# Mixture of experts: the down products as three float32r products of split operands

## The edit

The down product becomes three float32r products as well: high activations by high weights, high activations by the weights' rest, and the activations' rest by high weights. A unit's 8 down matmuls become 24 of 128 columns. For each unit ScalarE copies the activations to float32r (`high`), GpSimd subtracts that copy (`low`); for each expert GpSimd also splits the down weights. The matmuls of a unit wait for the high part, and the last eight of them for the rest too. GpSimd's split of the next expert's weights stands behind the first `low` of an expert; VectorE's product waits for `low` of two units before instead of the down product, and the load of an expert's weights waits for splits instead of down products.

```diff
--- before.py
+++ after.py
@@ -870,13 +870,14 @@
         def _(sp):
 
             for e in range(WRING, EXPERTS):
-                sp.wait_ge(m.s_down_unit, BATCH * FCH * (e - WRING + 1))
+                sp.wait_ge(m.s_w_lo, e - WRING + 1)
+                sp.wait_ge(m.s_wd_lo, e - WRING + 1)
                 load_expert(sp, m, d, layer, e)
 
         @block.gpsimd
         def _(pool):
 
-            for e in range(EXPERTS):
+            def split(e):
                 w = e % WRING
                 if e >= WRING:
                     pool.wait_ge(m.s_expert[w], 3 * 16)
@@ -885,6 +886,24 @@
                     pool.tensor_copy(m.w_hi[:, w, :], m.wgu[:, w, :]).then_inc(m.s_w_hi, 1)
                 pool.wait_ge(m.s_w_hi, e + 1)
                 pool.tensor_tensor(m.w_lo[:, w, :], m.wgu[:, w, :], m.w_hi[:, w, :].bitcast(F32), ALU.subtract).then_inc(m.s_w_lo, 1)
+                if e >= 2:
+                    pool.wait_ge(m.s_down_unit, BATCH * FCH * (e - 1))
+                pool.tensor_copy(m.wd_hi[:, e % 2, :, :], m.wd[:, w, :, :]).then_inc(m.s_wd_hi, 1)
+                pool.wait_ge(m.s_wd_hi, e + 1)
+                pool.tensor_tensor(m.wd_lo[:, e % 2, :, :], m.wd[:, w, :, :], m.wd_hi[:, e % 2, :, :].bitcast(F32), ALU.subtract).then_inc(m.s_wd_lo, 1)
+
+            def low(i):
+                pool.wait_ge(m.s_a_hi, i + 1)
+                if i >= 2:
+                    pool.wait_ge(m.s_down_unit, i - 1)
+                pool.tensor_tensor(m.act_lo[i % 2], m.act_in[i % 2], m.act_hi[i % 2].bitcast(F32), ALU.subtract).then_inc(m.s_a_lo, 1)
+
+            split(0)
+            for e in range(EXPERTS):
+                for k in range(BATCH * FCH):
+                    if k == 1 and e + 1 < EXPERTS:
+                        split(e + 1)
+                    low(e * BATCH * FCH + k)
 
         @block.vector
         def _(dve):
@@ -892,7 +911,7 @@
                 dve.wait_ge(m.s_silu, i + 1)
                 dve.wait_ge(m.s_up, i + 1)
                 if i >= 2:
-                    dve.wait_ge(m.s_down_unit, i - 1)
+                    dve.wait_ge(m.s_a_lo, i - 1)
                 dve.tensor_tensor(m.act_in[i % 2][:, :], m.up_bank[:, :], m.silu[i % 2][:, :], ALU.mult).then_inc(m.s_gated, 1)
 
             for b in range(BATCH):
@@ -984,6 +1003,12 @@
                     act.wait_ge(m.s_gated, i - 1)
                 act.activation(m.silu[i % 2][:, :], m.gate_bank[:, :], ACT.Silu).then_inc(m.s_silu, 1)
 
+            def high(i):
+                act.wait_ge(m.s_gated, i + 1)
+                if i >= 2:
+                    act.wait_ge(m.s_down_unit, i - 1)
+                act.copy(m.act_hi[i % 2], m.act_in[i % 2]).then_inc(m.s_a_hi, 1)
+
             for b in range(BATCH):
                 act.wait_ge(m.s_norm_v, 3 * b + 2)
                 act.activation(m.stat[:, 1, b, :], m.stat[:, 0, b, :], ACT.Ln, bias=m.eps[:, 0:1], scale=1.0 / C).then_inc(m.s_norm_a, 1)
@@ -998,12 +1023,15 @@
                     act.wait_ge(m.s_hT, i + 1)
 
                     act.copy(m.h_hi[:, t], m.h[:, t]).then_inc(m.s_h_hi, 1)
+            high(0)
             silu(1)
 
             act.wait_ge(m.s_pick, 2)
             act.activation(m.pick[:, 1, :, :], m.pick[:, 0, :, :], ACT.Exp).then_inc(m.s_routed, 1)
             for i in range(2, parts):
+                high(i - 1)
                 silu(i)
+            high(parts - 1)
 
         @block.tensor
         def _(pe):
@@ -1050,15 +1078,21 @@
             def down(i):
 
                 n, f = divmod(i, FCH)
-                pe.wait_ge(m.s_gated, i + 1)
+                pe.wait_ge(m.s_a_hi, i + 1)
+                pe.wait_ge(m.s_wd_lo, n // BATCH + 1)
                 if f == 0 and n == 1:
                     pe.wait_ge(m.s_pick, 2)
                 if f == 0 and n >= 2:
                     pe.wait_ge(m.s_weighed, TT * (n - 1))
+                w = n // BATCH % 2
                 for tt in range(TT):
-                    mm = pe.matmul(m.down_bank[n % 2][:, tt * C:(tt + 1) * C], m.act_in[i % 2][:, tt * P:(tt + 1) * P],
-                                   m.wd[:, n // BATCH % WRING, f, :], start=(f == 0 and tt % 4 == 0), stop=(f == FCH - 1),
-                                   skip_group_check=True)
+                    for y, weight in enumerate((m.wd_hi, m.wd_lo)):
+                        pe.matmul(m.down_bank[n % 2][:, tt * C:(tt + 1) * C], m.act_hi[i % 2][:, tt * P:(tt + 1) * P], weight[:, w, f, :],
+                                  start=(f == 0 and tt % 4 == 0 and y == 0), stop=False, skip_group_check=True)
+                pe.wait_ge(m.s_a_lo, i + 1)
+                for tt in range(TT):
+                    mm = pe.matmul(m.down_bank[n % 2][:, tt * C:(tt + 1) * C], m.act_lo[i % 2][:, tt * P:(tt + 1) * P], m.wd_hi[:, w, f, :],
+                                   start=False, stop=(f == FCH - 1), skip_group_check=True)
                 mm.then_inc(m.s_down_unit, 1)
 
             turn(0)
@@ -1080,10 +1114,12 @@
     parts = [room[:, i * HALF:(i + 1) * HALF] for i in range(2 * Q_RING)]
     m.q_hi, m.q_lo = parts[0::2], parts[1::2]
     m.w_hi, m.w_lo = (room[:, i * WRING * 2 * FF:(i + 1) * WRING * 2 * FF].rearrange("p (w n) -> p w n", w=WRING) for i in range(2))
+    query_rest = room[:, 2 * WRING * 2 * FF:]
     room = m.sb("key_room", [P, 4 * K_RING * HALF], F32R)
     parts = [room[:, i * 2 * HALF:(i + 1) * 2 * HALF].rearrange("p (g t) -> p g t", g=2) for i in range(2 * K_RING)]
     m.k_hi, m.k_lo = parts[0::2], parts[1::2]
     m.h_hi, m.h_lo = (room[:, i * BATCH * T:(i + 1) * BATCH * T] for i in range(2))
+    key_rest = room[:, 2 * BATCH * T:]
     m.shift = [m.sb(f"shift{i}", [P, HALF], F32R) for i in range(SHIFTS)]
     m.shift_one = m.sb("shift_one", [P, P], F32R)
     m.values = [m.sb(f"values{i}", [P, 4, NKV * HD]) for i in range(K_RING)]
@@ -1101,6 +1137,10 @@
     m.normal = m.moe
     m.h = flat[:, 4 * T:6 * T]
     m.act_in = [m.probs[1 + i][:, :, :].rearrange("p k n -> p (k n)") for i in range(2)]
+    m.act_hi = [query_rest, key_rest[:, 0:T]]
+    m.act_lo = [key_rest[:, T:2 * T], m.sb("act_lo", [P, T], F32R)[:, :]]
+    rest = m.sb("down_split", [P, 2 * 2 * FCH * C], F32R)
+    m.wd_hi, m.wd_lo = (rest[:, i * 2 * FCH * C:(i + 1) * 2 * FCH * C].rearrange("p (w j c) -> p w j c", w=2, c=C) for i in range(2))
     m.x, m.square = m.sb("x", [P, BATCH, TT, C]), m.sb("square", [P, TT, C])
     m.recip, m.outT = m.sb("recip", [P, HALF]), m.sb("outT", [C, HALF])
     m.maxima = [m.sb(f"maxima{i}", [P, 2, 4]) for i in range(2)]
...
```

More of the change, by code:

```diff
@@ L1597, in semaphores @@
     m.s_up = m.sem("up")
+    m.s_wd_hi = m.sem("wd_hi")
+    m.s_wd_lo = m.sem("wd_lo")
+    m.s_a_hi = m.sem("a_hi")
+    m.s_a_lo = m.sem("a_lo")
     m.s_gated = m.sem("gated")
```

## What the kernel has to compute

```python
def _moe(x, wr, wg, wu, wd):
    logits = x @ wr
    probs = jax.nn.softmax(logits, axis=-1)
    topv, topi = jax.lax.top_k(probs, K)
    topv = topv / jnp.sum(topv, axis=-1, keepdims=True)
    comb = jnp.sum(jax.nn.one_hot(topi, E, dtype=x.dtype) * topv[..., None], axis=-2)
    out = jnp.zeros_like(x)
    for e in range(E):
        h = jax.nn.silu(x @ wg[e]) * (x @ wu[e])
        out = out + comb[..., e:e + 1] * (h @ wd[e])
    return out
...
for l in range(L):
    x = jnp.clip(x + _attention(_rms(x, ln1_w[l]), ...), -100.0, 100.0)
    x = jnp.clip(x + _moe(_rms(x, ln2_w[l]), ...), -100.0, 100.0)
```

## Baseline

| | before |
|---|---|
| median of 3 runs | 3602.8 us (3594.08 to 3604.77) |
| profiled execution | 3599.52 us, span 3597.8 us |
| TensorE matmul (PE) busy | 3028.2 us, 84% |
| TensorE weight load (PEld) busy | 1653.9 us, 46% |
| VectorE (DVE) busy | 2295.9 us, 64% |
| ScalarE (ACT) busy | 1613.4 us, 45% |
| GpSimd (POOL) busy | 1619.0 us, 45% |
| mean granted TensorE clock | 0.933 of full speed |

### Its profile

One profiled execution on the slowest core, in us unless ns is written; L12 is line 12 of the kernel. 1 busy time (PEld: TensorE's weight loads), 2 busy tenths in 40 slices (PEclk: granted clock), 3 DMA queues, 4 the chain that ended last, 5 costly groups with the idle time before them and its releaser, 6 DMA issues. The chain is left out here.

```text
span 3597.8 us, 52228 instructions
## 1 busy us (share of the span) xinstructions
PE 3028.2 (84%) x17704; PEld 1653.9 (46%) x17704; DVE 2295.9 (64%) x4622; ACT 1613.4 (45%) x2148; POOL 1619.0 (45%) x1670
## 2 busy tenths in 40 slices
PE   5776775889997978989988969899979689999898
PEld 2213212444444854444447834444448544444387
DVE  5336335777785547787765557868845577777654
ACT  3683783545453224455442235454532254554421
POOL 0000004768764017677661046676730176786510
PEclk9897897999998989999998979999989899999989
DMA  1000003001000011001000020010000110110001
GB/s 37 2 6 18 2 7 95 19 15 31 16 13 1 19 45 31 15 22 31 7 7 10 10 65 19 17 30 16 10 1 18 54 25 14 27 25 10 4 14 29
DMA packets 73345, 75.14 MB, mean 21 GB/s; under 512 B 16352, under 2 KB 50272, under 8 KB 73056
## 3 DMA queue, kind: packets, MB, share of 16 engines
q1 hardware_dynamic: 73056, 71.53, 7.8%
HBM read 24.81 MB, written 3.15 MB: 8 GB/s over the span
## 5 line engine op out<-in xcount | busy, mean ns | idle before, releaser
L669 ACT ACTIVATE probs<-banks 128x1024 f32<-128x1024 f32 (+1 forms) x512 | 496.6, 970 | 495.5 <-PE banks L824 486.7
L557 POOL TENSOR_TENSOR prob_sum<-prob_sum,probs 128x512 f32<-128x512 f32 (+3 forms) x640 | 677.6, 1059 | 26.3 <-POOL prob_sum L557 16.1
L502 DVE TENSOR_TENSOR prob_sum<-prob_sum,probs 128x512 f32<-128x512 f32 (+3 forms) x640 | 571.6, 894 | 76.6 <-POOL probs L545 40.6
L814 PE MATMUL banks<-query_room,key_room 64*128 64x512 f32 (+2 forms) x4608 | 582.1, 367 | 35.5 <-DMA shift<-maxrow 18.7
L844 PE MATMUL banks<-probs,values 128*64 128x512 f32 (+3 forms) x2560 | 497.4, 484 | 3.3 <-POOL probs L545 3.3
L814 PEld LDWEIGHTS banks<-query_room,key_room 64*128 64x128 f32 x4608 | 370.6, 189 | 260.8 <-issue 138.8
L1032 PE MATMUL banks<-key_room,query_room 128*128 128x512 f32 x1536 | 401.2, 412 | 17.1 <-DVE key_room L910 13.6
L476 DVE TENSOR_REDUCE earlier<-banks 128x1 f32<-128x512 f32 x512 | 328.2, 681 | 114.4 <-PE banks L755 112.8
L755 PE MATMUL banks<-key_room,query_room 64*128 64x512 f32 (+3 forms) x1536 | 319.6, 413 | 75.2 <-ACT query_room L604 28.8
L533 POOL TENSOR_TENSOR swapped<-swapped,sin 128x512 f32<-128x512 f32 x160 | 223.5, 1397 | 315.5 <-DMA swapped<-raw 315.5
L564 POOL TENSOR_TENSOR mixed<-mixed,recip 128x512 f32<-128x512 f32 x128 | 171.4, 1339 | 426.3 <-ACT recip L629 426.3
(11 more groups left out here) (179 smaller groups left out, 3909.6 us busy)
## 6 DMA issues: line engine op xcount, KB each, us to landing
swapped<-raw SPq DMA_DIRECT2D x640, 64.0 KB, 2.0
wgu<-in_wg_dram SPq DMA_DIRECT2D x32, 128.0 KB, 2.6
wgu<-in_wu_dram SPq DMA_DIRECT2D x32, 128.0 KB, 2.8
wd<-in_wd_dram SPq DMA_DIRECT2D x32, 128.0 KB, 3.1
shift<-maxrow SPq DMA_DIRECT2D x256, 2.0 KB
wq<-in_wq_pairs_dram SPq DMA_DIRECT2D x4, 512.0 KB, 3.5
wo<-in_wo_pairs_dram SPq DMA_DIRECT2D x4, 512.0 KB, 5.9
total<-in_x_dram SPq DMA_DIRECT2D x2, 512.0 KB, 4.2
```

What stands on the lines that cost most here:

```text
L502: dve.tensor_tensor(to, to, m.probs[s % PROBS][:, 0, column:column + HALF - q0], ALU.add).then_inc(m.s_add_v, 1)
L557: pool.tensor_tensor(to, to, m.probs[s % PROBS][:, 1, column:column + HALF - q0], ALU.add).then_inc(m.s_add_p, 1)
L669: act.activation(to[:, :, q0:HALF], scores[:, :].rearrange("p (k q) -> p k q", k=2)[:, :, q0:HALF], ACT.Exp, scale=1.0 / math.sqrt(HD)).th ...
L814: pe.matmul(scores[:, i * HALF + column:i * HALF + column + HALF - q0], stationary[rows, gp, t % 4 * P:(t % 4 + 1) * P], moving[rows, q0:H ...
```

## Timing with the edit

The edit cost 3.3% of the run time.

| | before | after |
|---|---|---|
| median | 3600.68 us (4 runs, 3594.08 to 3604.77) | 3720.55 us (4 runs, 3712.44 to 3720.62) |
| profiled execution | 3599.52 us, span 3597.8 us | 3720.5 us, span 3718.8 us |
| TensorE matmul busy | 3028.2 us | 3155.1 us |
| ScalarE busy | 1613.4 us | 1747.1 us |
| GpSimd busy | 1619.0 us | 1955.4 us |

The kernel became slower: ratio 1.033, 95% interval 1.0315 to 1.0346, 120 us.

What follows compares the result with a forecast made beforehand. The prediction took the chain over ScalarE and GpSimd, with each expert's split, to bound the experts blocks: 10 to 25 us more, plus 10 us for the layers' last units, about 30 us slower, 3635 us, range 3580 to 3725.

Steps and rivals of the forecast that it cites:

- TensorE bounds the experts blocks: Experts blocks before the change: TensorE repeats a unit every 4.52 us without a gap, 1.95 us of it the down product.
- A pair of weight load and 128-column float32r matmul takes 70 ns: Down product: 54 ns of streaming plus something for loads, 1.68 us for 24, so 4.25 us of TensorE a unit.
- one pass instead of two: Down product: the shortest float32r record, 217 ns against 270 ns for float32, was taken to speak for a single pass.
- something for weight loads: Down product: the allowance that brought 54 ns of streaming for 128 columns to 70 ns a matmul.
- The rival that was named: Down product: a 128-column float32r pair needs float32's 122 ns, a unit 5.5 us, the kernel 3728 us; no chance given.
- A longer chain over ScalarE and GpSimd now ties the units: Experts blocks: product, copy, subtraction and handovers, 6.9 us, then matmuls and next gate: 8.7 us for two units.
- the split delays one unit of each expert: GpSimd: each expert's 3.2 us split delays the second subtraction by about 1.5 us; an expert takes 18.5 to 19 us.
- The last unit's chain: End of each layer: the last unit's chain adds about 2.5 us a layer, 10 us in the kernel.

## Review

### Why the prediction was wrong in its size

A unit is 128 hidden channels of one expert for 1024 tokens, 128 of them in all. The direction was right (slower), the size was not: 3635 us was forecast and 3720.55 us measured, a loss of some 30 us against 120 us.

- **TensorE bounds the experts blocks, 4.52 us a unit, 2.57 us of it gate and up.** Right, before and after: TensorE has no idle time in a steady unit of either kernel, and gate and up take nearly what they took (2.63 us before, 2.67 us after, from the start of their loads to that of the next).
- **A pair of weight load and 128-column float32r matmul takes 70 ns, 24 of them 1.68 us.** This step failed. A pair takes 120 ns, 24 take 2.89 us, and the unit 5.46 us. The guess came from the shortest float32r record, 217 ns against 270 ns, read as one pass instead of two. Whether that reading is right stays open (the shortest down record after takes 220 ns, but the median is 275 ns, the median of float32 before). The length of a record is not the pace of a stream: with half the moving columns the median was still 277 ns, and with half the stationary columns 222 ns. And "something for weight loads" was guessed where rows were at hand: loads of 8, 64 and 128 columns take 83, 136 and 191 ns, some 110 ns for 128 columns. With 120 ns put in for 70, the term alone moves by 24 x 50 ns x 128 units = 154 us.
- **The main cause of the loss is the weight loads: 24 for a unit instead of 16, at nearly the same 120 ns each.** A unit takes 5.46 us instead of 4.52, and 128 units x 0.94 us = 120 us. With half the moving columns behind the same loads the kernel took 3720.31 us, no different; with half the stationary columns and the same moving ones the pairs started 71 ns apart and the kernel took 3617.83 us. So the load, not the streaming, sets the pace of a pair. Float32 already ran at about that pace: plain float32 matmuls of only 8 moving columns behind loads of 128 start 115 ns apart in the kernel after, against 122 ns with 128. A faster stream could therefore save next to nothing.
  The Trainium skill, "TensorE: Matmul & The Clock Gate", section "LDWEIGHTS (loading the stationary operand)", states that a load's time is the number of columns divided by 1.2 GHz and does not depend on the rows; worked out from it, 128 columns would take 107 ns, an estimate. The trace agrees with the rule: 0.86 ns for each column between 64 and 128, nearly the same for 32 rows as for 128, and 119 ns from start to start. The same page, section "Weight-path perf modes — Fast Weight Load (FWL) and DoubleRow", states that the fast load is off where the input type is FP32; the float32r pairs of this case keep the pace of the float32 ones, 120 against 122 ns.
- **The rival that was named: a pair needs the 122 ns of float32, a unit 5.5 us, the kernel 3728 us.** This is what happened, to 8 us. It was told only as what stretches the range upwards, and the range ended at 3725 us, below it.
- **A longer chain over ScalarE and GpSimd now ties the units, 4.4 us a unit, and the split delays one unit of each expert.** Right as a mechanism, wrong as the bound. By itself (all copies, subtractions, splits and waits, with the old float32 matmuls) it made the kernel 24 us slower, ratio 1.0076 (1.0058 to 1.0095), near the 20 to 35 us that the prediction gave the chain and its ends. But 4.4 us a unit did not bind: with half the stationary columns, where a pair took 71 ns, nearly the 70 ns forecast, three units of four took 4.25 us, TensorE's own 24 x 71 ns + 2.57 us = 4.27 us, and only the one with the split 5.33 us. In the kernel after, TensorE is slower still, the activations' rest is ready 2 us before it is wanted, and TensorE waits 2.3 us for GpSimd in the whole profile. The two costs are not added: the larger hides the other. Sizes were near: 2.41 us for the subtraction (2.64 forecast), 1.05 us for the copy (1.03).
- **The last unit's chain adds 2.5 us a layer.** The number was met at the one end that is clean to read: from the last product of VectorE to the end of the span 19.2 us before, 21.7 us after. These 2.5 us hold the last unit's longer down product too; with the chain and the old matmuls that end took 22.5 us.

What stays open: that the pace of 120 ns is some 10 ns above what the slope of the load gives is not explained by any run here.

### What to carry to other kernels

Cost a matmul with few moving columns by the larger of its load and its stream, and take the load's pace from rows of the same width (start to start in a dense stretch), not from the length of one record. A type that streams faster gained nothing here, where every 128 moving columns need a new load of 128 columns (120 ns a pair against 122), and three products instead of one brought more loads, 24 instead of 16. Hold the operand that is used again and move the long one: the same three products with 6 loads and 512 moving columns each, instead of 24 with 128, took 106 us less, though that kernel (3614.48 us, its product left transposed) was no faster than the one before (3608.18 us). When two mechanisms bound the same unit, work out each alone and take the larger one.

### What the runs showed of the hardware that was not expected

- A stream of load and matmul pairs with 128 stationary columns ran at 120 ns a pair with 128 moving float32r columns and took the same total time with 64 (3720.55 and 3720.31 us); in the first, 54 ns of streaming (an estimate, a quarter of the 214 ns of 512 columns) is wholly hidden behind the loads.
- With 64 stationary columns the pairs started 71 ns apart, 48 ns less for 64 columns less.
- With 512 moving columns behind each load, gate and up ran at 214 ns a matmul, above the 120 ns of a pair that waits for its load: there the load is hidden.
- The length of a matmul's record told nothing of its columns in a dense stretch: 275 ns at the median with 128 moving columns, 277 ns with 64, both behind loads of 128.
- The pace of such pairs goes with the granted clock: the router's 32 loads in the first experts block of the kernel before, where the mean granted clock was 0.55 (from 1157 to 1164 us), took 6.39 us, some 200 ns each; at a granted clock of 1.00 in the kernel after they start 115 ns apart.
